# An edge-network message-passing kernel: VectorE's preparations of step one are split up and put in the order of use

## What was changed

All edits are in order and placement; the arithmetic stays. The slot mask is built in three parts (104, 364 and 338 tiles) instead of at once: the first where the whole was, the second ahead of the first turn, the third after it; ScalarE waits for the third ahead of its second turn. The test of the slot range (`unfit_part`) moves behind the first picks, the tests of the order (`order_flags`) into the step. `find_rows(0)` moves behind the first turn, so its chunks run in turns 1 to 25, `order_flags` after them, and the row numbers (`slot_rows_of_nodes`) after turn 26 instead of after turn 30. `split` opens each of steps two to six, where before it closed every `update`, the last one too. ScalarE loads the table of Sqrt while it waits for its first DMAs.

```diff
@@ -63,6 +63,7 @@
 PE_FROM = TB - NPE
 PICKS = 2 * NPE * P
 
+MASK_PARTS = ((0, 8 * TB), (8 * TB, 36 * TB), (36 * TB, TILES))
 CH = -(-N // P)
 NPAD = CH * P
 GROUP = 4
@@ -70,7 +71,7 @@
 LO_CH = 13
 PICK_ROWS = BATCHES + 2
 SLOT_FILL = ZERO // (TB * P // D) * (TB * P // D)
-assert GROUPS == 7 and BATCHES * TB == TILES and ITERS * 2 == BATCHES and ITERS > CH
+assert GROUPS == 7 and BATCHES * TB == TILES and ITERS * 2 == BATCHES and ITERS > CH + 2
 
 
 def chunks(g):
@@ -551,6 +552,7 @@
             act.sem_inc(eh_out[1], 16)
             act.wait_ge(zeroed, 3)
 
+            nc.scalar.preload_act_table(ACT.Sqrt)
             act.dma_start(slot_rows[ZERO:ZERO + 1, :], zeros[:, :]).then_inc(slot_out, 16)
             act.dma_start(slot_rows[0:SLOT_FILL, :].rearrange("(p a) d -> p (a d)", a=TB * P // D),
                           attr[1][0:SLOT_FILL * D // (TB * P), :]).then_inc(slot_out, 16)
@@ -733,6 +735,7 @@
                 sum_out(m)
 
             first_turn(0, False)
+            act.wait_ge(mask_made, 2)
             with act.Fori(1, ITERS) as j:
                 first_turn(j, True)
             slots_out(ITERS - 1, ITERS - 1)
@@ -845,15 +848,16 @@
             link(nc.vector.reduce_max(unfit[:, :], junk[:, :], AX.X))
 
             link(nc.vector.tensor_tensor(dst_f[:, :], dst_f[:, :], first_b[:, :], ALU.subtract))
-            link(nc.vector.reduce_max(unfit_part[:, :], dst_f[:, :], AX.X))
-            link(nc.vector.scalar_tensor_tensor(unfit[:, :], unfit_part[:, :], float(SLOTS), unfit[:, :], ALU.is_ge,
-                                                ALU.max))
+
             mask_tr = mask[:, 0:TILES * SLOTS].rearrange("p (t r) -> p t r", r=SLOTS)
-            for r in range(SLOTS):
-                ins = nc.vector.tensor_single_scalar(mask_tr[:, :, r], dst_f[:, :], float(r), ALU.is_equal)
-            link(ins)
+
+            def mask_part(a, b):
+                for r in range(SLOTS):
+                    ins = nc.vector.tensor_single_scalar(mask_tr[:, a:b, r], dst_f[:, a:b], float(r), ALU.is_equal)
+                link(ins)
+
+            mask_part(*MASK_PARTS[0])
             nc.vector.tensor_copy(mask[:, TILES * SLOTS:], mask[:, 0:2 * ROWS]).then_inc(mask_made, 1)
-
@@ -864,13 +868,17 @@
                                          junk[:, 0:TILES - 1], ALU.mult))
             link(nc.vector.tensor_scalar(carry_slot[:, 0:TILES - 1], carry_slot[:, 0:TILES - 1], -1.0, None, ALU.add))
 
-
-            link(nc.vector.tensor_scalar(dst_f[:, :], junk[:, :], float(SLOTS), 0.0, ALU.is_gt, ALU.add,
-                                         accum_out=unordered[:, 0:1]))
-            link(nc.vector.tensor_scalar(dst_f[:, :], junk[:, :], 1.0, 0.0, ALU.is_lt, ALU.add,
-                                         accum_out=unordered[:, 1:2]))
-            link(nc.vector.tensor_tensor(junk[:, 0:TILES - 1], last_b[:, 0:TILES - 1], first_b[:, 1:TILES], ALU.is_gt))
-            link(nc.vector.reduce_max(unordered[:, 2:3], junk[:, 0:TILES - 1], AX.X))
+            def order_flags():
+
+                link(nc.vector.tensor_tensor(junk[:, :], last_b[:, :], first_b[:, :], ALU.subtract))
+                link(nc.vector.tensor_scalar(junk[:, :], junk[:, :], 1.0, None, ALU.add))
+                link(nc.vector.tensor_scalar(dst_f[:, :], junk[:, :], float(SLOTS), 0.0, ALU.is_gt, ALU.add,
+                                             accum_out=unordered[:, 0:1]))
+                link(nc.vector.tensor_scalar(dst_f[:, :], junk[:, :], 1.0, 0.0, ALU.is_lt, ALU.add,
+                                             accum_out=unordered[:, 1:2]))
+                link(nc.vector.tensor_tensor(junk[:, 0:TILES - 1], last_b[:, 0:TILES - 1], first_b[:, 1:TILES],
+                                             ALU.is_gt))
+                link(nc.vector.reduce_max(unordered[:, 2:3], junk[:, 0:TILES - 1], AX.X))
 
             def split(base=0):
 
@@ -903,6 +911,10 @@
             picks(0, 0, 16)
             picks(1, 1, 16)
             stage(0, slice(0, NPE), slice(0, ROWS))
+            mask_part(*MASK_PARTS[1])
+            link(nc.vector.reduce_max(unfit_part[:, :], dst_f[:, :], AX.X))
+            link(nc.vector.scalar_tensor_tensor(unfit[:, :], unfit_part[:, :], float(SLOTS), unfit[:, :], ALU.is_ge,
+                                                ALU.max))
 
             def wait_gathered(m, u, h, first):
                 k = 16 * dma_count(h, first)
@@ -982,7 +994,7 @@
                     batch = j * 2 + u + 1
                     stage(1 - u, bass.ds(batch * NPE, NPE), bass.ds(batch * ROWS, ROWS))
 
-            def update(rounds, steps, loaded, base, parts=True):
+            def update(rounds, steps, loaded, base):
 
                 def sums(g):
 
@@ -1022,9 +1034,6 @@
                 state(4)
                 state(5)
                 state(6)
-                if parts:
-                    dve.wait_ge(h_ready, rounds * GROUPS + GROUPS)
-                    split(base)
 
             link_p, links_p = chain(prep_order)
             per_chunk = 4
@@ -1048,46 +1057,54 @@
                                                       ALU.is_equal, ALU.mult, accum_out=first_of_b[:, one]), base)
 
 
-            before = links[0]
-            find_rows(0)
+            def slot_rows_of_nodes():
+
+                link(nc.vector.reduce_max(unordered[:, 3:4], unordered[:, 0:3], AX.X))
+                link(nc.vector.tensor_scalar(unordered[:, 3:4], unordered[:, 3:4], float(ITERS), float(ITERS), ALU.mult, ALU.min))
+                nc.vector.tensor_scalar(iters_needed[:, :], iters_f[:, :], unordered[:, 3:4], None, ALU.max)
+
+
+                link(nc.vector.tensor_tensor(t0[:, :], tile_b[:, :], tile_a[:, :], ALU.subtract))
+
+                link(nc.vector.reduce_max(unfit_part[:, :], t0[:, :], AX.X))
+                nc.vector.scalar_tensor_tensor(unfit[:, :], unfit_part[:, :], 1.0, unfit[:, :], ALU.is_gt,
+                                               ALU.max).then_inc(unfit_ready, 1)
+                link(nc.vector.tensor_tensor(t1[:, :], node_f[:, :], first_of_b[:, :], ALU.subtract))
+                link(nc.vector.scalar_tensor_tensor(t1[:, :], tile_b[:, :], float(SLOTS), t1[:, :], ALU.mult, ALU.add))
+                link(nc.vector.tensor_scalar(t1[:, :], t1[:, :], float(-ZERO), None, ALU.add))
+                link(nc.vector.scalar_tensor_tensor(t1[:, :], t0[:, :], 0.0, t1[:, :], ALU.is_ge, ALU.mult))
+                link(nc.vector.tensor_scalar(t1[:, :], t1[:, :], float(ZERO), 0.0, ALU.add, ALU.max))
+                link(nc.vector.tensor_scalar(t1[:, :], t1[:, :], float(ZERO), None, ALU.min))
+                nc.vector.tensor_copy(row_idx[:, :], t1[:, :]).then_inc(rows_ready, 1)
+
             turn(0, 0, True, False)
-            with dve.Fori(1, CH) as j:
-                find_rows(j)
+            mask_part(*MASK_PARTS[2])
+            dve.sem_inc(mask_made, 1)
+            with dve.Fori(1, CH + 1) as j:
+                find_rows(j - 1)
                 turn(0, j, True, True)
-            with dve.Fori(CH, ITERS) as j:
+            order_flags()
+            turn(0, CH + 1, True, True)
+            slot_rows_of_nodes()
+            with dve.Fori(CH + 2, ITERS) as j:
                 turn(0, j, True, True)
             part_c(0, ITERS - 1)
-
-            link(nc.vector.reduce_max(unordered[:, 3:4], unordered[:, 0:3], AX.X))
-            link(nc.vector.tensor_scalar(unordered[:, 3:4], unordered[:, 3:4], float(ITERS), float(ITERS), ALU.mult, ALU.min))
-            nc.vector.tensor_scalar(iters_needed[:, :], iters_f[:, :], unordered[:, 3:4], None, ALU.max)
-
-
-            link(nc.vector.tensor_tensor(t0[:, :], tile_b[:, :], tile_a[:, :], ALU.subtract))
-
-            link(nc.vector.reduce_max(unfit_part[:, :], t0[:, :], AX.X))
-            nc.vector.scalar_tensor_tensor(unfit[:, :], unfit_part[:, :], 1.0, unfit[:, :], ALU.is_gt,
-                                           ALU.max).then_inc(unfit_ready, 1)
-            link(nc.vector.tensor_tensor(t1[:, :], node_f[:, :], first_of_b[:, :], ALU.subtract))
-            link(nc.vector.scalar_tensor_tensor(t1[:, :], tile_b[:, :], float(SLOTS), t1[:, :], ALU.mult, ALU.add))
-            link(nc.vector.tensor_scalar(t1[:, :], t1[:, :], float(-ZERO), None, ALU.add))
-            link(nc.vector.scalar_tensor_tensor(t1[:, :], t0[:, :], 0.0, t1[:, :], ALU.is_ge, ALU.mult))
-            link(nc.vector.tensor_scalar(t1[:, :], t1[:, :], float(ZERO), 0.0, ALU.add, ALU.max))
-            link(nc.vector.tensor_scalar(t1[:, :], t1[:, :], float(ZERO), None, ALU.min))
-            nc.vector.tensor_copy(row_idx[:, :], t1[:, :]).then_inc(rows_ready, 1)
 
             before = links[0]
             per_update = 4 * GROUPS
             update(1, 0, lambda k: 16 * k, 0)
-            per_step = links[0] - before
+            per_step = per_update + 1
+            assert links[0] == before + per_update
             with dve.Fori(1, STEPS) as s:
+                links[0] = before - 1
```

(7 more changed lines are left out.)

## The computation

```python
h = out = relu(relu(layernorm(x)) @ lin0_w.T + lin0_b)
eh  = relu(edge_attr @ en1_w.T + en1_b)                 # 103125 x 128
w_e = (eh @ en2_w.T + en2_b).reshape(-1, 32, 32)
for _ in range(6):
    msg = einsum('ei,eio->eo', out[src], w_e)
    agg = segment_sum(msg, dst, 3125) + conv_bias
    out = h = gru_cell(relu(agg), h)
return x + out
```

## Baseline

| | |
|---|---|
| median time (3 runs) | 4629.94 us (4629.83 to 4631.04) |
| profiled execution | 4624.33 us, span 4622.5 us |
| mean granted TensorE clock | 0.969 of full speed |
| busy, PE / PEld | 4366.4 us (94%) / 3885.8 us (84%) |
| busy, DVE / ACT / POOL | 3330.0 (72%) / 2694.6 (58%) / 3377.9 us (73%) |
| chain that ended last | PE 37%, POOL 31%, issue 16%, DVE 7%, DMA 7% |

### One profiled run, no edit

One profiled execution on the slowest core, in us unless ns is written; L12 is line 12 of the kernel. 1 busy time (PEld: TensorE's weight loads), 2 busy tenths in 40 slices (PEclk: granted clock), 3 DMA queues, 4 the chain that ended last, 5 costly groups with the idle time before them and its releaser, 6 DMA issues.

```text
span 4622.5 us, 120113 instructions
## 1 busy us (share of the span) xinstructions
PE 4366.4 (94%) x40243; PEld 3885.8 (84%) x40243; DVE 3330.0 (72%) x5560; ACT 2694.6 (58%) x5233; POOL 3377.9 (73%) x3573
## 2 busy tenths in 40 slices
PE   7999999699999989999979999998999998999997
PEld 6999999588888878888868888877888886888886
DVE  7676765477777767777767777766777776777776
ACT  3666666356666546656646666654655664666664
POOL 5777777477777767777767777776777776777776
PEclk8999999799999989999989999999999998999998
DMA  4444444244444334444424444433443443444343
GB/s 107 117 118 113 121 111 120 79 109 112 111 111 116 109 80 119 111 111 111 117 77 117 113 111 111 114 97 100 114 111 111 112 118 74 119 112 111 111 116 79
DMA packets 339906, 500.50 MB, mean 108 GB/s; under 512 B 135898, under 2 KB 289308, under 8 KB 339880
## 3 DMA queue, kind: packets, MB, share of 16 engines
q1 hardware_dynamic: 189566, 436.55, 30.4%
q0 software_dynamic: 113920, 58.55, 9.3%
q10 hardware_dynamic: 36394, 5.07, 0.7%
HBM read 437.75 MB, written 62.13 MB: 108 GB/s over the span
## 4 chain that ended last, share of the span: by engine, by line
PE 37%; POOL 31%; issue 16%; DVE 7%; DMA 7%; ACT 1%; POOLq 1%; DVEq 1%; ACTq 0%
POOL xg L488 28%; PE g_ps L1278 16%; PE cand_ps L1262 7%; DMA xg<-node_table,idx_now 6%; PE eh_ps L1244 4%; PE slot_bank L1315 4%; PE slot_bank L1295 3%; DVE xm L916 2%; POOL agg L502 2%; PE eh_ps L1262 2%; DVE xg L940 1%; PE slot_bank L1324 1%; DVE kept L935 1%; ACT xs_in L635 1%; PE cand_ps L1178 0%
## 5 line engine op out<-in xcount | busy, mean ns | idle before, releaser
L488 POOL DMA_INDIRECT xg<-node_table,idx_now x3410 | 3230.1, 947 | 1146.7 <-issue 1089.2
L1278 PE MATMUL g_ps<-xm,eh 128*128 128x224 f32 x9672 | 2197.2, 364 | 65.2 <-DVE xm L916 65.1
L1278 PEld LDWEIGHTS g_ps<-xm,eh 128*128 128x128 f32 x9672 | 1737.3, 191 | 234.8 <-issue 102.2
L653 ACT COPY g_sb<-g_ps 128x448 f32<-128x448 f32 (+1 forms) x2604 | 1327.6, 523 | 964.0 <-PE g_ps L1278 946.1
L916 DVE TENSOR_TENSOR xm<-xg,mask_bank 128x1344 f32<-128x1344 f32 x744 | 1240.8, 1668 | 567.5 <-DMA xg<-node_table,idx_now 559.4
L1262 PE MATMUL cand_ps<-h_parts,pick 128*128 128x416 f32 (+1 forms) x3224 | 816.3, 379 | 16.8 <-DVE pick L893 14.8
L940 DVE TENSOR_REDUCE xg<-kept 128x64 f32<-128x832 f32 (+1 forms) x744 | 732.1, 984 | 25.6
L935 DVE TENSOR_TENSOR kept<-cand_ps,chunk_mask 128x416 f32<-128x416 f32 x806 | 458.3, 585 | 353.9 <-PE cand_ps L1262 343.4
L1262 PEld LDWEIGHTS cand_ps<-h_parts,pick 128*128 128x128 f32 x3224 | 588.2, 191 | 26.9 <-DVE h_parts L882 15.0
L1262 PE MATMUL eh_ps<-h_parts,pick 128*128 128x416 f32 (+1 forms) x2480 | 559.7, 368 | 30.7 <-DVE h_parts L882 30.7
L1315 PE MATMUL slot_bank<-g_sb,w_sb 128*32 128x182 f32 x11904 | 551.1, 320 | 5.0 <-ACT g_sb L653 5.0
(11 more groups left out here) (145 smaller groups left out, 1807.1 us busy)
## 6 DMA issues: line engine op xcount, KB each, us to landing
eh<-eh_rows SPq DMA_DIRECT2D x311, 832.0 KB
lo_now<-lo_rows SPq DMA_DIRECT2D x374, 256.0 KB
xg<-node_table,idx_now POOLq DMA_INDIRECT x3410
eh_rows<-eh SPq DMA_DIRECT2D x63, 832.0 KB, 3.7
attr<-attr_t SPq DMA_DIRECT2D x63, 214.5 KB
slot_rows<-slot_sb ACTq DMA_DIRECT2D x186, 22.8 KB
node_table<-mh SPq DMA_DIRECT2D x42, 64.0 KB
agg<-slot_rows,row_idx POOLq DMA_INDIRECT x150, 2.3
```

What stands on the lines that cost most here:

```text
L488: pool.indirect_dma_start(xg[u][:, t, :], None, table, bass.IndirectOffsetOnAxis(ap=idx_now[u][:, t:t + 1], axis=0))\
L653: nc.scalar.copy(g_sb[:, :, t:t + k, :], g_ps[q % G_BANKS][:, 0:k * TC].rearrange("k (t i r) -> k i t r", i=D, r=SLOTS))\
L1278: last = nc.tensor.matmul(g_ps[q % G_BANKS][:, (t % 2) * TC:(t % 2 + 1) * TC], eh[u][:, t * K:(t + 1) * K], xm[u][:, t, :, :].rearrange("p ...
```

## Forecast, written ahead of the run

TensorE was taken to pace step one, and the update after it to wait for GpSimd. 24 + 2.4 + 1.5 - 0.5 gave about 27.5 us saved, so 4602.5 us, range 4597 to 4611 us.

## Measured

| | before | after |
|---|---|---|
| median time | 4630.49 us (4629.83 to 4632.0, 4 runs) | 4603.09 us (4598.31 to 4605.14, 4 runs) |
| profiled execution, its span | 4624.33 us, 4622.5 us | 4598.31 us, 4596.5 us |
| mean granted TensorE clock | 0.969 | 0.971 |

A forecast was written before the change was run, and what follows sets the result against it.

The forecast's parts named there:

- Some 24 us earlier into step two: End of step one: with row numbers made after turn 26, step two starts about 24 us earlier.
- 7 us for seven values that GpSimd loads: GpSimd, end of step one: some 7 us between row numbers and first node-sum gather, now starting at 841 us.
- gathers of node sums from 848 us on: GpSimd, end of step one: the 25 gathers start at about 848 instead of 872 us and still last 31 us.
- the old 10.97 us behind them: GpSimd, between the gathers of node sums and step two's first gather: the 10.97 us stay.
- Nothing given back later: Steps after step one: none of the gain is lost, as they hang on the same queue of gathers.
- The rival: Later steps: shorter idle stretches cost TensorE 1% of clock over some 3,700 us, ending at 4640 us; slower given 0.02.
- 2.4 us at the end for the unused last split: End of the program: dropping the unused last split saves 2.4 us, 4612.64 less 4610.23 us.
- 1.5 us kept of the opening: Opening: of 5 us gained, most is lost again after turn 0 to third mask part and row search; 1.5 us stay.
- the forecast said 14: VectorE, opening: sheds about 14 us ahead of its first turn, from mask (11.21 us), flags and first row search.
- 5 us were forecast: Opening: the source gathers, already issued from 37 us on, leave 5 us of what VectorE sheds.
- 0.5 us for the order flags as one lump: Order flags, as one 5.7 us lump: cost perhaps 0.5 us.

## Review

### Why the prediction was right, and where steps of it missed

The forecast was 4602.5 us (4597 to 4611), faster; measured were 4603.09 us. The mechanism that carries it was right. That the two agree to 0.6 us is luck: the changed kernel's four executions lie between 4598.31 and 4605.14 us, and some terms were off in opposite directions. Forecast were 25.5 us up to the start of step two (24 by the gathers of node sums, 1.5 by the opening), 0.5 us lost to the order flags and 2.4 us at the end; in the two traces it was 24.3 us up to step two, the opening's loss included, 0.5 us lost behind it, and 2.2 us at the end, 26.0 in all.

**The main cause: row numbers that were finished only when the step was over held GpSimd back.** In step one GpSimd is through with its source gathers some 20 us before the last carry of its turns. In the later steps it goes straight on to the gathers of node sums, 0.30 us behind the last source gather; in step one it stood idle for 30.98 us, as VectorE wrote `row_idx` only at 864.69 us. The gathers, 25 at 1.25 us each, then lay bare behind the step. With the numbers at 753.61 us, GpSimd starts them at 844.78 instead of 872.03 us, and 15 of the 25 start ahead of the last carry. Two runs show that this is all of the measured gain: with only the row numbers put back late the changed kernel took 4630.63 us, the time of the kernel before (0.9999, interval 0.999 to 1.0009); with only the row numbers moved early the kernel before took 4604.94 us (0.9945, interval 0.9929 to 0.9962).

**Some 24 us earlier into step two: right in sum, by terms that were off.** Step two's first source gather went from 914.09 to 889.75 us, 24.3 us. The forecast had it thus: 7 us for seven values that GpSimd loads, gathers of node sums from 848 us on, and the old 10.97 us behind them. The first term was wrong. The seven loads still happen, but while earlier gathers are being worked off: they start between 836.6 and 841.1 us, ahead of the last source gather at 842.32 us, which stands before them in the program. They cost only where GpSimd had run dry, 7.2 us from the row numbers to the first gather before and 1.51 us of idle time after. So the first gather of node sums came 3.2 us ahead of the 848 us. These 3 us were not kept, as the queue of gathers no longer ends the update; that both errors cancel is luck. The queue's gap to the next step grew to 13.73 us, and the chain of waits runs through TensorE and ScalarE instead (kernel after):

```profile
876.21 0.87 PE g_ps L1186 x4
877.10 0.59 ACT mh_t L583
877.82 2.05 PE cand_ps L1195 x8
879.87 0.87 PE g_ps L1186 x4
880.75 0.59 ACT mh_t L583
881.48 2.06 PE cand_ps L1195 x8
883.56 0.39 ACT gates L591
887.19 1.41 DMA node_table<-mh
```

In the kernel before, VectorE's seven additions at the head of this chain, one for each group of node sums, all waited for gathers, 27.2 us in sum. In the kernel after none does. The first starts at 864.58 us, right behind the carry of the last turn, when 16 of the 25 gathers have started. From there a group of the GRU cell takes 3.66 us of transposing, copying and multiplying (876.21 to 879.87), less than the 5.0 us of its four gathers, but the chain started so much later that it also ends later: the last gather starts at 874.95 us, the last products at 881.48 us. So step two now starts a stretch of work behind the end of step one's turns (26.35 us behind the last carry; 27.00 us in the kernel with the row numbers alone moved, 25.43 us in the one with the third mask part ahead of the first turn), the start of the gathers no longer sets it, and the 2.2 us by which the turns ended later are in the 24.3 us too. The forecast had left the queue of gathers on the path here.

TensorE runs most of this chain at 1.2 GHz, a granted clock of 0.50. The columns are the length, PE, PEld, DVE, ACT and POOL busy (each with its count), the granted clock, the DMA share and GB/s (kernel after):

```profile
868.00:884.00 16.00, 13.89 (x61) 11.81 (x59) 8.66 (x34) 5.91 (x16) 6.19 (x7) 0.50 0.21 28
```

Eight of its products (`cand_ps`) take 2.05 us there; with the third mask part moved, eight of them that still ran at a granted clock of 1.00 took 1.13 us.

**Nothing given back later: right.** From step two's to step six's first source gather it took 2958.94 us before and 2959.45 us after. The rival, less granted clock for TensorE after shorter idle stretches, which would have cost some 37 us, did not come: the mean clock was 0.969 before and 0.971 after. The distance scatters more than the 0.5 us: in the four profiled variants it was 2957.9, 2958.9, 2964.3 and 2964.6 us, the two long ones at mean clocks of 0.965 and 0.966. A loss of a microsecond or two is not excluded by it.

**2.4 us at the end for the unused last split: right.** The final addition followed the last new state by 2.64 us before and by 0.22 us after; with the split put back it was 2.64 us again. At 0.05% of the time this is seen in the trace alone.

**1.5 us kept of the opening: wrong; it lost 2.2 us.** VectorE did shed work ahead of the first turn, 12.8 us of it where the forecast said 14 (its first read of the turn came 7.1 us earlier, at 50.20 us, in spite of 5.69 us of new waiting), and TensorE's first product with `xm` came at 56.05 instead of 60.13 us, 4.1 us earlier, for which 5 us were forecast. But the third mask part (4.84 us) and the row search (4.3 us to the next read) then stood together between the first turn and the second. They moved the first read of the second turn from 82.02 to 83.70 us, while TensorE, being earlier, was ready for the fetch behind it at 80.60 us and waited 3.83 us. The forecast saw this row, and took the loss to be bounded by the gain. Of the 3.7 us between its 1.5 us kept and the 2.2 us lost, 2.1 us are three sizes. VectorE came out of the first turn 3.55 us earlier (74.14 instead of 77.69 us), and not 5; the mask part with the gap behind it held it for 5.24 us; and the fetch had about 1 us of slack behind the read, and not 1.5 (the read moved by 1.68 us, the fetch only by 0.63). The other 1.6 us are a term that the forecast left out, the clock. Four microseconds of both profiles, the kernel before and then the kernel after, and three of them again (columns as above):

```profile
84.00:88.00 4.00, 4.00 (x73) 3.06 (x72) 3.93 (x5) 1.86 (x5) 3.08 (x4) 1.00 0.72 225
```

```profile
84.00:88.00 4.00, 3.56 (x40) 2.42 (x44) 3.93 (x6) 0.00 (x0) 2.93 (x4) 0.66 0.60 118
85.40:88.40 3.00, 3.00 (x45) 1.88 (x45) 2.96 (x4) 0.00 (x0) 2.14 (x3) 0.50 0.73 149
```

Behind the wait the granted clock averages 0.66, and from 85.40 to 88.40 us it is 0.50, that is 1.2 instead of 2.4 GHz. TensorE, which sat idle for the first 0.44 us, gets through 40 products where it got through 73. The way from the fetch to the second turn's first product takes 5.44 us (84.44 to 89.88) instead of 3.88 us (83.81 to 87.69). So 0.6 us of delay and 1.6 us of slow clock make the 2.2 us. The Trainium skill, in "TensorE: Matmul & The Clock Gate", Part 1: The HAM clock gate, tells that throttled is the default state and that activity releases it, with the two levels 1.2 and 2.4 GHz. The rows here agree, as the lower level comes behind the wait and from 89.40 us on the clock is 1.00 again. In the update behind step one the measurement decides otherwise: there the clock stayed at 0.50 from 868 to 884 us, though TensorE was busy for 13.89 of the 16 us. The same wait of 3.8 to 3.9 us, and 5.47 us from the fetch to the second turn, stand in the traces of two more kernels with the third mask part at this place. The main cause of this loss is that place: with the part moved ahead of the first turn TensorE no longer waited, the second turn started at 84.30 us, and the last carry of step one came at 858.25 us, 5.15 us earlier than in the changed kernel and 2.9 us earlier than before. Its time of 4599.18 us lies too near to 4603.09 us to be told apart (0.9933 with 0.9917 to 0.995, against 0.9939 with 0.9922 to 0.9956).

**0.5 us for the order flags as one lump: wrong, they cost nothing.** The carries of three turns around them start at 710.69, 737.86 and 762.40 us, 51.71 us for two turns, and 51.74 us before (708.53 to 760.27). The turn with the flags was 1.3 us longer at this mark and the next one as much shorter. Nor did anything else cost time there: the second turn started 2.19 us later than before, and the last carry of the step was 2.22 us later.

### What to carry to other kernels

Look in each stage for the engine that has finished early and ask what it waits for: here a few short operations of 25 columns, placed behind the last turn only because they were written there, kept the gather queue idle for 31 us, once, and moving them was worth all of the gain that the times show. Work moved out of a prologue has to go where its engine has idle time: the same 4.8 us of mask cost TensorE a 3.8 us wait and part of its clock between two turns, and nearly vanished in a DMA wait ahead of the first. Once a queue no longer ends a stage, making it still earlier gives nothing; look up which chain has taken over.

### What was not expected of the hardware

In these traces GpSimd's instructions run ahead of its indirect DMAs: seven loads that stand behind the last source gather in the program started at 836.6 to 841.1 us, and that gather at 842.32 us. The seven loads of a register (0.30 us each) with the operations around them cost 7.2 us, up to the first gather, when nothing was under way (row numbers at 864.87 us, first gather at 872.03 us), and 1.51 us of idle time between gathers when they were issued while gathers were pending. A wait of TensorE of 3.83 us cost about 1.6 us more behind it, by products at a granted clock of 0.50 for 3 us. In the update behind step one the clock stayed at 0.50 for 16 us, in which TensorE was busy for 13.89 us, and doubled what its products there take (2.05 us for eight, against 1.13 us at 1.00).
